# Two masked attentions in a decoder kernel: both transposes of a step ahead of its value products

## The chip, the cores and the metric

The kernel runs on one core of one Trainium2 chip. The metric is the device time of one execution in microseconds (us), the median of several runs.

## The reference

The reference is a decoder of two layers on x of shape (8, 128, 512) in float32, six blocks one after the other, each with a residual and a layer norm: attention with 32 heads, a linear cross attention, a linear layer with adapters, a state space block, a cross attention with 16 heads of 4 members, and a routed linear layer. The change touches the two softmax attentions. Cut to what matters:

```python
# first: 32 heads of 16
scores = jnp.einsum('bhqd,bhkd->bhqk', q, k) / jnp.sqrt(jnp.float32(D_K))
attn = jax.nn.softmax(scores, axis=-1)
out = jnp.einsum('bhqk,bhkd->bhqd', attn, v)
...
# second: 16 heads of 4 members of 8, softmax over the keys for each member
scores = jnp.einsum('bhqdm,bhkdm->bhqkm', qh, kh) / math.sqrt(dk)
weights = jax.nn.softmax(scores, axis=3)
out = jnp.einsum('bhqkm,bhkdm->bhqdm', weights, vh)
```

## The kernel before

The blocks follow one another, with a barrier between them. Each engine has its own queue, written by hand with semaphores; an engine runs its queue in order. Both attentions have the same build: a loop over pairs of batch rows, three passes of a loop (`run`, L322 and L1748) and a last pass written out apart. In a pass a *unit* is one bank of 128 x 512 scores, four heads (or the four members of a head) side by side, with keys that are masked by zeros so that one product gives all four. The first attention has 16 units to a pass, the second 32 (`NU`).

A unit goes through these hands: TensorE writes its scores to one of four banks (`scores`, L565 and L2045). VectorE takes the maximum of each row (L490, L1942) and subtracts it (L492, L1944). ScalarE takes the exponential into `probs`, which has two places (L428, L1863). TensorE transposes the four 128 x 128 blocks into one of two banks (`turn`, L573 and L2053, through `transposes`, L530 and L2011), after a wait for the exponential. ScalarE copies them to `probsT`, four deep in the first attention and eight in the second (L425, L1860). TensorE multiplies them with the values, and with ones for the sums of the rows: 32 small products of 32 columns each (`values`, L577 and L2057, products at L589 and L2069). These run in the tile form 128*32; the transposes run in 128*128, the scores in 128*128 in the first attention and in 64*128 in the second. After every fourth of the products of a pass, ScalarE copies the result out (`copy_sums`), VectorE takes the reciprocal of the sums (`invert`, L481 and L1933) and GpSimd divides and splits the result in a high and a low part (`divide_and_split`).

TensorE's loop over k is the place of the change. With i = 2k, a step issues the scores of units i and i + 1, the transposes of unit i - 2, the products of step k - `LAG` (2 in the first attention, 3 in the second), and the transposes of unit i - 1. In step i = `NU`, the first without scores, the transposes of the next pair's input follow (`enter_next`); then come the steps with products alone, and then the next pair's projections (`project_next`) and the output product of this pair.

VectorE's loop takes the units one by one. Behind the subtraction of some even units it has a reciprocal: units 10 and 14 in the first attention, 16 and 24 in the second. In the second attention two normalisations of the next pair (`normalize`, L210) stand behind unit 16 as well, in the loop's passes alone. In the last pass VectorE has the statistics of six earlier rows (`norm.gather`, L194) ahead of units 2 to 7.

Of the kernel before, what the change touches and what calls it, by code (L numbers as in the profile page):

```python
# [31 lines left out]
def nth(turn, per, k, given=0):  # L32

    return turn * per + k + 1 + given
# [238 lines left out]
def attention0(nc, c, t, res, norm, x, w_attn, later):  # L273
# [5 lines left out]
    with ExitStack() as s:  # L279
# [23 lines left out]
        NU = 16  # L303
# [45 lines left out]
        with nc.Block() as block:  # L349

            @block.sync
            def _(sp):
                sp.dma_start(xin[:, :, :], x[0:2, :, :].rearrange("b t d -> t b d")).then_inc(x_in, 16)
                for i, name in enumerate(ORDER):
                    sp.dma_start(raw[i][:, :, :], w_attn["qkvo".index(name)].rearrange("(k p) n -> p k n", p=P))\
                        .then_inc(w_in[i], 16)
                sp.dma_start(res[:, :, :], x.rearrange("b t d -> t b d")).then_inc(res_in, 16)

                def load(n):
                    sp.dma_start(xin[:, :, :], x[at(n * 2, 2), :, :].rearrange("b t d -> t b d")).then_inc(x_in, 16)  # L360

                ring_s.wait_taken(sp, None, ("x", 1))
                load(1)
                with sp.Fori(0, PAIRS - 2) as it:
                    ring_s.wait_taken(sp, it, ("x", 1))
                    load(it + 2)
                later.issue(sp)
                sp.wait_ge(res_in, 16)
# [154 lines left out]
            @block.tensor  # L523
            def _(pe):
                pe.sem_inc(ring_s.filled, SPARE)

                def transposes(src, ring, it, use):
                    bank = ring.to_fill(pe, it, use)
                    for k in range(KT):
                        ins = nc.tensor.transpose(bank[:, k * P:(k + 1) * P], src[:, k * P:(k + 1) * P], t["ident"][:, :])  # L530
                    ins.then_inc(ring.filled, 1)

                def both(h, lo, j, k):
                    return h[:, k, j * P:(j + 1) * P], lo[:, k, j * P:(j + 1) * P]

                def enter(it, n):
                    pe.wait_ge(x_in, nth(n, 1, 0) * 16)
                    for j in range(2):
                        transposes(xin[:, j], ring_s, it, ("x", j))

                def project(it, n):
                    ring_s.wait_taken(pe, it, ("x", 1))
                    for i, name in enumerate("kq"):
                        if it is None:
                            pe.wait_ge(w_lo, i + 1)
                        for half in range(2):
                            bank = ring_a.to_fill(pe, it, (name, half))
                            for e in range(2):
                                cols = slice((2 * half + e) * P, (2 * half + e + 1) * P)
                                ins = split_products(nc, bank[:, e * 2 * P:(e + 1) * 2 * P],  # L550
                                                     [(wh[name][:, k, cols], wl[name][:, k, cols]) for k in range(KT)],
                                                     [(xh[:, k, :], xl[:, k, :]) for k in range(KT)])
                            ins.then_inc(ring_a.filled, 1)
                    if it is None:
                        pe.wait_ge(w_lo, 3)
                    for j in range(2):
                        bank = ring_a.to_fill(pe, it, ("v", j))
                        split_products(nc, bank[:, :], [both(xh, xl, j, k) for k in range(KT)],
                                       [(wh["v"][:, k], wl["v"][:, k]) for k in range(KT)]).then_inc(ring_a.filled, 1)

                def attend(it, enter_next, project_next):
                    pe.wait_ge(km_ready, nth(it, 4, 3))

                    pe.wait_ge(ring_a.freed, nth(it, NU + 6, 5, 2))
                    def scores(i):  # L565
                        j, u = divmod(i, 8)
                        e, r = divmod(u, 2)
                        toks = slice(j * P, (j + 1) * P)
                        nc.tensor.matmul(ring_s.value(it, i)[1][:, :].rearrange("p (h k) -> p h k", h=4),
                                         qz[:, r, e, toks], km[:, :, e, toks], start=True, stop=True)\  # L570
                            .then_inc(ring_s.filled, 1)

                    def turn(n):  # L573
                        pe.wait_ge(probs_ready, nth(it, NU, n, 2))
                        transposes(probs[:, n % 2], ring_a, it, n)

                    def values(p):  # L577

                        j, e = divmod(p, KT)
                        if p % 2 == 0:  # L580
                            ring_o.to_fill(pe, it, p // 2)
                        bank = ring_o.tiles[p // 2 % 2]
                        ring_a.wait_taken(pe, it, 2 * p + 1)
                        for m in range(2):
                            for kind in range(2):
                                for strip in range(4):
                                    r, h = strip // 2, 2 * (strip % 2) + m
                                    place = kind * 2 * P + (e % 2) * P
                                    ins = nc.tensor.matmul(  # L589
                                        bank[32 * strip:32 * strip + 32, place:place + P],  # L590
                                        member[:, m] if kind else va[:, j, 8 * e + 4 * r + h],
                                        probsT[:, (2 * p + r) % DEEP, h * P:(h + 1) * P],
                                        start=p % 2 == 0 and m == 0 and kind == 0, stop=True, skip_group_check=True)
                        ins.then_inc(pv_done, 1)

                    for k in range(NU // 2 + LAG):
                        i = 2 * k
                        if i < NU:
                            ring_s.to_fill(pe, it, i + 1)
                            scores(i)  # L600
                            scores(i + 1)
                        if 2 <= i <= NU:
                            turn(i - 2)
                        if k >= LAG:
                            values(k - LAG)
                        if 2 <= i <= NU:
                            turn(i - 1)
                        if i == NU:
                            enter_next()
                    project_next()  # L610
                    pe.wait_ge(w_lo, 4)
                    for j in range(2):
                        pe.wait_ge(o_lo, nth(it, 4, 2 * j + 1, 2))
                        bank = ring_s.to_fill(pe, it, ("out", j))
                        split_products(nc, bank[:, :], [both(oh, ol, j, k) for k in range(KT)],
                                       [(wh["o"][:, k], wl["o"][:, k]) for k in range(KT)]).then_inc(ring_s.filled, 1)

                enter(None, 0)
                project(None, 0)
                run(pe, enter, project, attend, last_enter=lambda: pe.sem_inc(ring_s.filled, SKIPPED))  # L620


# [1065 lines left out]
def attention1(nc, c, t, res, norm, ctx, w_qkv, w_oT, b_o, small, later):  # L1688
# [5 lines left out]
    with ExitStack() as s:  # L1694
# [32 lines left out]
        NU = 2 * H1  # L1727
# [47 lines left out]
        with nc.Block() as block:  # L1775
# [229 lines left out]
            def _(pe):  # L2005
# [35 lines left out]
                def attend(it, enter_next, project_next):  # L2041
# [11 lines left out]
                    def turn(n):  # L2053
                        pe.wait_ge(probs_ready, nth(it, NU, n, 2))
                        transposes(probs[:, n % 2], ring_a, it, n)
# [20 lines left out]
                    for k in range(NU // 2 + LAG):  # L2076
                        i = 2 * k
                        if i < NU:
                            ring_s.to_fill(pe, it, i + 1)
                            scores(i)  # L2080
                            scores(i + 1)
                        if 2 <= i <= NU:
                            turn(i - 2)
                        if k >= LAG:
                            values(k - LAG)
                        if 2 <= i <= NU:
                            turn(i - 1)
                        if i == NU:
                            enter_next()
                    project_next()  # L2090
# [9 lines left out]
                for f in range(FOLDS):  # L2100
                    i, k = divmod(f, KT)
# [304 lines left out]
```

## Time and profile before

| what | value |
|---|---|
| median of 3 runs | 2258.0 us (2257.96 to 2258.77) |
| the profiled execution | 2255.66 us |
| its span | 2253.9 us |
| TensorE busy | 2111.6 us, 94% |
| VectorE busy | 1609.2 us, 71% |
| ScalarE busy | 1178.5 us, 52% |
| GpSimd busy | 942.6 us, 42% |

The span runs from the first to the last instruction of the profiled execution; what is left of its time lies around it. An engine's busy time is the sum of its instructions over the whole program, where different blocks have different limits. In the rows of the timeline, a matmul's length includes the way through the array, so that instructions overlap; the pitch of two starts says more than a length.

### The profile page before, as it was taken

To read this page: it belongs to the slowest core of one execution; us is meant where nothing else is said; L and a number is where in the kernel's file an instruction comes from. 1 tells how busy PE (TensorE), PEld (TensorE's weight loads), DVE (VectorE), ACT (ScalarE), POOL (GpSimd) and SP (SyncE) were. 2 spreads that over 40 slices of the span, in tenths; PEclk is the share of its full clock that TensorE was granted. 3 is DMA by queue.
4 is the path that set the end of the run, shared out by engine and by line. 5 is a ranking of instruction groups with operands and counts; after the bars stand their busy time and mean duration, and the time that the engine had idled before them with its cause. 6 is when DMAs were issued, how large, how long until landed. Compare 5 with 4: busy or idle time off the path is not lost. (4 is left out here: it accounts for less than half of the span.)

```text
span 2253.9 us, 43097 instructions
## 1 busy us (share of the span) xinstructions
PE 2111.6 (94%) x14464; PEld 1656.7 (74%) x14464; DVE 1609.2 (71%) x2310; ACT 1178.5 (52%) x1719; POOL 942.6 (42%) x683
## 2 busy tenths in 40 slices
PE   7999787999999999999999999999999769999977
PEld 5777665778877877878877877877887666775656
DVE  5556757886687588588588588578678467678677
ACT  4444413674575475376376267367356226566541
POOL 1111122584485386188178178168348310111021
PEclk9999988999999999999999999999999889999988
DMA  3000202111011011011012011011001020010001
GB/s 131 10 19 0 61 1 69 51 58 38 29 58 38 15 57 52 14 46 64 0 58 67 0 44 57 23 43 55 17 30 39 1 98 1 11 44 2 1 2 38
DMA packets 39445, 81.35 MB, mean 36 GB/s; under 512 B 8712, under 2 KB 10376, under 8 KB 39368
## 3 DMA queue, kind: packets, MB, share of 16 engines
q1 hardware_dynamic: 39288, 80.01, 10.6%
q8 instruction: 54, 0.88, 0.2%
q0 software_dynamic: 80, 0.26, 0.1%
q14 instruction: 23, 0.19, 0.0%
HBM read 77.37 MB, written 2.88 MB: 36 GB/s over the span
## 5 line engine op out<-in xcount | busy, mean ns | idle before, releaser
L1364 DVE SCALAR_TENSOR_TENSOR m_conv<-m_x,m_par,m_conv 128x508 f32<-128x508 f32 (+2 forms) x384 | 283.8, 739 | 25.6 <-ACT m_conv L1232 3.6
L1205 POOL TENSOR_TENSOR m_yg<-m_yg,m_gate 128x512 f32 (+1 forms) x128 | 220.4, 1722 | 127.4 <-ACT m_gate L1320 106.2
L1450 DVE TENSOR_TENSOR m_decay<-m_decay,m_cb 128x1024 f32<-128x1024 f32 x128 | 223.6, 1747 | 69.8 <-ACT m_decay L1308 69.8
L222 PE MATMUL m_x<-m_x_high,m_wih 128*128 128x512 f32 x512 | 221.0, 432 | 4.4 <-DVE m_conv L1364 4.4
L1478 DVE TENSOR_TENSOR m_ygl<-m_yg,m_ygh 128x512 fp32r<-128x512 f32 x128 | 88.9, 695 | 180.7 <-ACT m_ygh L1225 179.8
L1308 ACT ACTIVATE m_decay<-m_decay 128x1024 f32<-128x1024 f32 x128 | 136.0, 1062 | 144.1 <-DVE m_decay L1459 143.5
L1225 ACT ACTIVATE m_ygh<-m_yg 128x512 fp32r<-128x512 f32 x128 | 80.5, 629 | 241.8 <-PE m_y L222 233.2
L1178 POOL TENSOR_TENSOR m_wil<-m_raw_in,m_wih 128x1024 fp32r<-128x1024 f32 x64 | 206.5, 3228 | 0.0
L222 PE MATMUL m_y<-m_woh,m_ygh 128*128 128x512 f32 x512 | 202.7, 396 | 2.0 <-DVE m_ygl L1478 1.4
L222 PE MATMUL m_x<-m_x_high,m_wil 128*128 128x512 f32 x512 | 201.5, 394 | 0.0
L222 PE MATMUL m_x<-m_x_low,m_wih 128*128 128x512 f32 x512 | 200.3, 391 | 0.0
L222 PE MATMUL m_y<-m_woh,m_ygl 128*128 128x512 f32 x512 | 200.1, 391 | 0.0
L222 PE MATMUL m_y<-m_wol,m_ygh 128*128 128x512 f32 x512 | 200.1, 391 | 0.0
L222 PE MATMUL m_g<-m_x_high,m_wih 128*128 128x512 f32 x512 | 199.2, 389 | 0.0
L222 PE MATMUL m_g<-m_x_low,m_wih 128*128 128x512 f32 x512 | 199.2, 389 | 0.0
L222 PE MATMUL m_g<-m_x_high,m_wil 128*128 128x512 f32 x512 | 199.1, 389 | 0.0
L1211 POOL TENSOR_TENSOR m_squares<-m_squares,m_gate 128x512 f32<-128x512 f32 x128 | 165.7, 1295 | 10.0
L1459 DVE TENSOR_SCALAR m_decay<-m_d 128x1024 f32<-128x1024 f32 x128 | 155.8, 1217 | 5.6 <-DVE m_cb L1376 5.6
L1178 POOL TENSOR_TENSOR m_ygl<-m_raw_bc,m_ygh 128x512 fp32r<-128x512 f32 x16 | 20.2, 1285 | 317.2 <-ACT m_ygh L1225 317.2
L1208 POOL TENSOR_TENSOR m_gate<-m_yg 128x512 f32 (+1 forms) x128 | 133.2, 1041 | 18.8 <-POOL m_yg L1205 7.4
L1765 POOL TENSOR_TENSOR c_mixer<-c_sums 128x256 f32<-128x256 f32 x16 | 11.9, 741 | 297.8 <-DVE c_sums L1933 297.8
L1636 PE MATMUL m_y<-m_decay,m_xdt 128*64 128x128 f32 x2048 | 127.2, 277 | 4.9 <-DVE m_decay L1450 4.9
(377 smaller groups left out, 5234.4 us busy)
## 6 DMA issues: line engine op xcount, KB each, us to landing
m_raw_in<-in_w_chunks SPq DMA_DIRECT2D x64, 512.0 KB, 3.3
m_raw_out<-in_w_out SPq DMA_DIRECT2D x64, 256.0 KB, 3.5
a_raw<-in_w_attn SPq DMA_DIRECT2D x4, 1024.0 KB, 10.4
m_raw_bc<-in_w_bc SPq DMA_DIRECT2D x8, 512.0 KB, 3.9
a_xin<-in_x SPq DMA_DIRECT2D x4, 512.0 KB, 3.8
res<-in_x SPq DMA_DIRECT2D x1, 2048.0 KB, 17.9
l_cin<-in_ctx SPq DMA_DIRECT2D x8, 256.0 KB, 2.7
m_diff_s<-cs_parts SPq DMA_DIRECT2D x128, 6.0 KB
```

Of the source, the lines that this page charges most:

```text
L222: ins = nc.tensor.matmul(out, a, b, start=first and k == 0 and m == 0, stop=last and k == n - 1 and m == 2)
L1178: nc.gpsimd.tensor_tensor(dst, src, high_part.bitcast(F32), ALU.subtract).then_inc(done, 1)
L1205: nc.gpsimd.tensor_tensor(y, y, gate[:, i, half], ALU.mult).then_inc(gated, 1)
L1208: nc.gpsimd.tensor_tensor(gate[:, i, half], y, y, ALU.mult).then_inc(squared, 1)
L1211: nc.gpsimd.tensor_tensor(sums, sums, gate[:, i, half], ALU.add).then_inc(summed, 1)
L1225: nc.scalar.activation(dst, src, ACT.Copy, scale=scale).then_inc(done, 1)
L1308: nc.scalar.activation(decay[:, half], decay[:, half], ACT.Exp).then_inc(decayed, 1)
L1364: ins = nc.vector.scalar_tensor_tensor(out=acc[:, :, d:], in0=bank[:, :, :P - d], scalar=taps(TAPS - 1 - d), in1=acc[:, :, d:], op0=ALU.mu ...
L1450: nc.vector.tensor_tensor(decay[:, half], decay[:, half], cb[:, 4 * half:4 * half + 4, :].rearrange("p b l -> p (b l)").unsqueeze(1) .to_b ...
L1459: nc.vector.tensor_scalar(decay[:, half].rearrange("p h n -> p (h n)"), bank[:, :], 0.0, None, ALU.min).then_inc(ring_d.freed, 1)
L1478: nc.vector.tensor_tensor(ygl[m][:, :, :], yg[:, 4 * m:4 * m + 4, b * P:(b + 1) * P], ygh[m][:, :, :].bitcast(F32), ALU.subtract).then_inc ...
L1636: ins = nc.tensor.matmul(bank[h * HD:(h + 1) * HD, cols], xdt[:, half, b, h * HD:(h + 1) * HD], decay[:, half, h, cols], start=True, stop= ...
```

## The change

In both attentions the second group of transposes of a step moves from behind the value products to ahead of them. Both groups then follow the scores, each with its own wait, and the products follow both. In step i = `NU` the products then stand between the last transposes and `enter_next`. Nothing else differs.

```diff
@@ -601,10 +601,9 @@
                             scores(i + 1)
                         if 2 <= i <= NU:
                             turn(i - 2)
+                            turn(i - 1)
                         if k >= LAG:
                             values(k - LAG)
-                        if 2 <= i <= NU:
-                            turn(i - 1)
                         if i == NU:
                             enter_next()
                     project_next()
@@ -2081,10 +2080,9 @@
                             scores(i + 1)
                         if 2 <= i <= NU:
                             turn(i - 2)
+                            turn(i - 1)
                         if k >= LAG:
                             values(k - LAG)
-                        if 2 <= i <= NU:
-                            turn(i - 1)
                         if i == NU:
                             enter_next()
                     project_next()
```

## Rows read from the trace of the kernel before

**Rows 1.** The page: the span, and each engine's busy time, share and instructions.

```profile
span 2253.9 us, 43097 instructions
...
PE 2111.6 (94%) x14464; PEld 1656.7 (74%) x14464; DVE 1609.2 (71%) x2310; ACT 1178.5 (52%) x1719; POOL 942.6 (42%) x683
```

**Rows 2.** Busy time in one pass of the second attention: length, then each engine's.

```profile
core 0: us, PE busy (x) PEld busy (x) DVE busy (x) ACT busy (x) POOL busy (x), PEclk, DMA share, GB/s
2036.11:2116.72 80.61, 76.64 (x866) 53.42 (x865) 58.41 (x82) 49.80 (x92) 9.95 (x14) 1.00 0.01 2
```

**Rows 3.** Timeline, TensorE, one step of the second attention: start, length, instruction, idle before.

```profile
2053.77 1.13 PE L2049 MATMUL c_bank<-c_km,c_qz 64*128 64x512 f32 x4
2054.83 0.66 PE L2011 MATMUL c_bank<-ident,c_work 128*128 128x128 f32 x4
2055.42 0.42 PE L2069 MATMUL c_bank<-c_work,c_va 128*32 128x128 f32 x8
...
2056.43 0.66 PE L2011 MATMUL c_bank<-ident,c_work 128*128 128x128 f32 x4
2057.01 1.13 PE L2049 MATMUL c_bank<-c_km,c_qz 64*128 64x512 f32 x4
```

**Rows 4.** Timeline, VectorE's even maximum and ScalarE's odd exponential of that step.

```profile
2054.93 0.69 DVE L1942 TENSOR_REDUCE c_peak<-c_bank 128x4 f32<-128x512 f32 x1 [0.51 <-PE c_bank L2049]
...
2057.70 0.63 ACT L1863 ACTIVATE c_work<-c_work 128x512 f32<-128x512 f32 x1
```

**Rows 5.** Timeline, second attention, units 16 and 17, and the next reciprocal's wait.

```profile
2062.75 0.99 DVE L210 TENSOR_SCALAR c_xin<-res,norm_mv,norm_rstd 128x512 f32 x2
2063.66 1.75 DVE L1933 RECIPROCAL c_sums<-c_bank 128x256 f32<-128x256 f32 x1
2065.33 0.63 DVE L1942 TENSOR_REDUCE c_peak<-c_bank 128x4 f32<-128x512 f32 x1
...
2066.72 0.63 ACT L1863 ACTIVATE c_work<-c_work 128x512 f32<-128x512 f32 x1 [2.50 <-DVE c_work L1944]
...
2065.16 0.43 PE L2069 MATMUL c_bank<-c_work,c_va 128*32 128x128 f32 x8
...
2067.40 0.66 PE L2011 MATMUL c_bank<-ident,c_work 128*128 128x128 f32 x4 [1.16 <-ACT c_work L1863]
...
2080.70 0.66 PE L2011 MATMUL c_bank<-ident,c_work 128*128 128x128 f32 x4 [0.25 <-ACT c_work L1863]
```

**Rows 6.** Timeline, first attention, end of the second pass.

```profile
114.07 0.66 PE L530 MATMUL a_bank<-ident,a_probs 128*128 128x128 f32 x4
114.56 1.88 PE L569 MATMUL a_bank<-a_km,a_qz 128*128 128x512 f32 x4
116.28 0.60 PE L530 MATMUL a_bank<-ident,a_probs 128*128 128x128 f32 x4
116.81 0.43 PE L589 MATMUL a_bank<-a_probsT,a_va 128*32 128x128 f32 x8
...
117.82 1.09 PE L530 MATMUL a_bank<-ident,a_probs 128*128 128x128 f32 x8
...
120.69 0.66 PE L530 MATMUL a_bank<-ident,a_probs 128*128 128x128 f32 x4 [0.44 <-ACT a_probs L428]
121.18 1.04 PE L530 MATMUL a_bank<-ident,a_xin 128*128 128x128 f32 x8
...
123.17 1.22 DVE L459 TENSOR_TENSOR a_xl<-a_bank,a_xh 128x512 fp32r<-128x512 f32 x2
...
124.52 0.38 PE L222 MATMUL a_bank<-a_xh,a_wh_k 128*128 128x256 f32 x1 [1.29 <-DVE a_xl L459]
```

**Rows 7.** Timeline, TensorE, second attention, end of the third pass.

```profile
2084.53 1.13 PE L2049 MATMUL c_bank<-c_km,c_qz 64*128 64x512 f32 x4
...
2089.99 1.04 PE L2011 MATMUL c_bank<-ident,c_xin 128*128 128x128 f32 x8
```

**Rows 8.** Timeline, TensorE, second attention, odd transposes early in the last pass.

```profile
2129.00 0.66 PE L2011 MATMUL c_bank<-ident,c_work 128*128 128x128 f32 x4 [0.25 <-ACT c_work L1863]
```

## The prediction, made before the changed kernel was built

> **What bounds the kernel now.** I read the page first, for the share of each engine, then one stretch of the changed attention, then its instructions in order of time. The page says TensorE: 94% of the span [rows 1]. The second attention says so too: one loop pass of 80.61 us has TensorE busy for 76.64 and VectorE for 58.41 [rows 2]. But busy time says nothing about slack, so the timeline decides. Names used below: a step is one turn of the loop over k; its scores are for units i and i+1, its transposes for the units of the step before, "even" and "odd". Products are the value products.
>
> In a settled step of the second attention TensorE runs without a gap: scores to transposes 1.06 us, transposes to products 0.59, products to transposes 1.01, transposes to scores 0.58, in all 3.24 [rows 3]. VectorE and ScalarE follow behind: from the start of the scores the even unit's maximum starts 1.16 later and the odd unit's exponential 3.93 later [rows 4]. An exponential's start comes 0.68 before the transposes that wait for it [rows 5]. So the odd probabilities can be turned at 3.93 + 0.68 = 4.61 after their scores began. Before the change they are asked for at 3.24 + 1.06 + 0.59 + 1.01 = 5.90. The difference, 1.29, is the cover that the products give. That it is used shows where VectorE is held up: between the even unit's subtraction and the odd unit's maximum stand two normalisations and a reciprocal, so that the odd maximum starts at 2065.33 and not at 2062.75, 2.58 late; products to odd transposes takes 2.24 there (2065.16 to 2067.40) and not 1.01, a loss of 1.23. At the next reciprocal, 1.67 late (2063.66 to 2065.33 is the pitch of one), the idle time is 0.25 where it was 1.16 at the first, so the loss is some 0.32 [rows 5].
>
> **The change, part by part.** No instruction is added, removed or altered, and no queue but TensorE's has another order. The odd unit's four transposes move ahead of 32 products; its wait for the odd exponential moves with them, and behind that wait now stand the products, the next scores and, in the last step with transposes, the next pair's entry. The products wait for copies of transposes of the step before, which are early in either order; the pace of the two banks for transposes is no tighter than ScalarE's copy, which each needs anyway. I cost these at nothing.
>
> 1. *Form changes, second attention.* Eight transposes in a row take 1.09 where four take 0.66, so the second four cost 0.43 [rows 6]. Alone between products and scores they cost 0.58 [rows 3]. The step becomes 1.06 + 0.43 + 0.59 + 1.01 = 3.09, 0.15 less: one change of tile form in four is gone. The price of products followed by scores isn't in the trace; the nearest row is products followed by transposes, 1.01, also a change of form. I take that; 0.1 either way is my bound.
> 2. *Form changes, first attention.* Its scores and transposes have one form. Transposes behind products cost 0.49 up to the scores, those behind scores 0.53 up to the products [rows 6]. Of the 0.49, 0.06 over 0.43 is the start behind the products, and the scores take it over when they stand there. Step 0.49 + 1.72 + 0.53 + 1.01 = 3.75 before and, with the 0.06 moved, 3.75 after. Gain nothing.
> 3. *Cover gone, second attention.* After the change the odd transposes are due at 3.09 + 1.06 + 0.43 = 4.58, and ready at 4.61: slack goes from 1.29 to nothing. The step settles at (4.61 + 0.59 + 1.01) / 2 = 3.11, as the odd exponential, its transposes, the products and the scores after next now make a ring of two steps. Gain 0.14 in each of the 13 steps with products between scores: -1.8 a pass. Every lateness of VectorE between the two units now lands whole on TensorE: 2.58 + 1.67 = 4.25 in place of 1.23 + 0.32 = 1.55, +2.7. What is late next is the scores, so VectorE's backlog clears, but TensorE gets nothing back.
> 4. *Start of a pass, second attention.* VectorE begins behind. The first odd transposes to stand ahead of products wait; between 0 and one run of products (1.01). I take 0.5.
> 5. *End of a pass, second attention.* Before, the next pair's transposes start 5.46 after the last scores (2084.53 to 2089.99) [rows 7]. After, 4.61 + 0.59 + 1.01 = 6.21: +0.75, and what follows them is unchanged.
>
> A loop pass: -1.8 + 2.7 + 0.5 + 0.75 = +2.15, three times +6.45. The last pass has six statistics on VectorE in its first steps; there TensorE already waits for probabilities (0.25 at 2129.00 [rows 8]), so the shift by a run of products is paid in full once, +1.0; two reciprocals without normalisations, 3.3 for 0.6, +2.7; steps -1.8; no entry, +0. In all +1.9.
>
> 6. *First attention.* The last odd transposes stand at 120.69, 6.13 after their scores at 114.56 [rows 6], with a reciprocal in the way. In mid pass the same lateness meets a deadline of 3.75 + 1.72 + 0.06 + 0.43 = 5.96: +0.2 at the one other reciprocal inside the steps. At the end products(6) come between transposes(15) and the entry: 120.69 + 0.53 + 1.01 = 122.23 for 121.18, +1.05. Projection waits for the split of the entry, which stood behind a reciprocal until 123.17 [rows 6]; so part of the 1.05 is hidden. Ends 0 and 1.05, I take 0.45. A loop pass +0.65, three times +1.95. The last pass: the statistics once +1.0, reciprocal +0.2, products 0.1 later at the end: +1.3.
>
> Sum: 6.45 + 1.9 + 1.95 + 1.3 = +11.6. The profiled execution lasts 2255.66 with a span of 2253.9; the median of the runs is 2258.0, 2.3 more. I set the sum on the median: 2269.6.
>
> **The rivals.**
> (A) *Faster: the cover was not needed.* The odd probabilities come as early as asked and stalls stay as they are; then 52 steps give 0.15 each, -7.8, 2250. For it: the four links of rows 3. Against: 4.61 against 4.58, and the 2.24 of rows 5, where even the old place was too early. It decides at a readiness 1.3 us earlier than rows 4 and 5 give. The Trainium skill, "TensorEngine Tiling (Array Packing)", section Key Properties, says that a change of tiling mode drains TensorE; by that rule alone, four changes becoming three in 52 steps and none saved in the first attention, this rival is the result. The trace agrees with the rule (0.58 where the form changes, 0.49 where it stays), but what it saves is not what ends last.
> (B) *No change.* VectorE catches up between reciprocals, so stalls stay at 1.55 and the starts cost nothing: second attention (-1.8 + 0.75) x 4 = -4.2, first attention's ends +2.3: 2256. Against: idle time of VectorE in a step falls with the step, so there is less to catch up with.
> (C) *Much slower.* Products to scores costs more than products to transposes, 0.16 more as a second change of form: 52 x 0.16 = 8.3 on top, 2278. Nothing in the rows speaks for it.
> (D) *The order doesn't change the work on the chip*: 2258. TensorE runs its queue in order in every row, so hardly.
>
> **How the numbers follow.** Forecast 0.74, A 0.07, B 0.12, C 0.06, D 0.01. Range: the bounds of 1, 4 and 6 take the forecast's case from about 2264 to 2276; reaching toward C and half way to B gives 2261 to 2278. A measurement here tells about 0.2%, 4.5 us, from no change. Slower 0.80 (forecast and C), same 0.13 (B and D), faster 0.07 (A).
>
> **What would show it.** Right: settled steps of 3.11 us in the second attention and 3.75 in the first; odd transposes that wait some 2.5 and 1.6 us for the exponential at the reciprocals; an idle time of TensorE of about 2 us ahead of transposes(15) in the first attention; entry 6.2 after the last scores. Wrong: steps of 3.24 still (part 1 fails), waits at the reciprocals as before (part 3 fails), or projection of the first attention starting a whole 1.05 later (part 6). A settled step under 3.05 would break the ring of part 3.

## The result, and the profile after

The changed kernel takes 2276.8 us (median of 4 runs, 2276.51 to 2282.55), the kernel before 2257.98 beside it: a ratio of 1.0093 [1.008, 1.0105], slower by 18.8 us where 11.6 was forecast. The page of the profiled execution, for [rows 1]:

```profile
span 2280.8 us, 43079 instructions
...
PE 2124.6 (93%) x14464; PEld 1667.2 (73%) x14464; DVE 1611.5 (71%) x2310; ACT 1176.0 (52%) x1719; POOL 943.1 (41%) x683
```

TensorE issues as many instructions as before and yet is busy for 13.0 us more, with a lower share. This execution is the longest of the four. The changed kernel was profiled a second time beside the experiments (`c0_after` below: 2276.69, span 2274.9), which stands near the median; the accounts are made with that one. The busy time of engines in its passes, for [rows 2]: one pass of the first attention, its four passes' sum, then the four of the second (each sum line closes one answer; behind the dots lie passes of the same kind):

```profile
core 0: us, PE busy (x) PEld busy (x) DVE busy (x) ACT busy (x) POOL busy (x), PEclk, DMA share, GB/s
92.69:150.17 57.48, 54.42 (x506) 40.68 (x505) 33.24 (x44) 24.83 (x46) 7.43 (x12) 1.00 0.05 18
...
sum 206.69, PE 194.22 PEld 141.42 DVE 129.06 ACT 93.28 POOL 26.00; mean PE 48.56 PEld 35.36 DVE 32.27 ACT 23.32 POOL 6.50
...
1878.54:1964.16 85.62, 78.95 (x866) 55.10 (x865) 59.15 (x82) 49.35 (x92) 9.95 (x14) 0.96 0.03 8
1964.16:2049.92 85.76, 78.70 (x865) 55.26 (x864) 58.70 (x82) 49.29 (x92) 9.90 (x14) 0.96 0.09 29
2049.92:2134.49 84.57, 77.19 (x866) 54.11 (x865) 58.69 (x82) 49.34 (x92) 9.95 (x14) 0.98 0.01 2
2134.49:2195.34 60.85, 52.50 (x706) 31.96 (x705) 51.52 (x75) 37.94 (x68) 5.62 (x9) 0.97 0.01 2
sum 316.80, PE 287.34 PEld 196.42 DVE 228.07 ACT 185.92 POOL 35.42; mean PE 71.83 PEld 49.11 DVE 57.02 ACT 46.48 POOL 8.85
...
1996.40:1999.90 3.50, 3.42 (x38) 2.61 (x40) 1.91 (x3) 2.25 (x4) 0.45 (x1) 0.51 0.00 0
```

The same view of the kernel before gives 201.44 for the first attention and 302.67 for the second (81.61, 81.56, 80.61, 58.89). So of 21.0 us between the spans, 5.25 lie in the first attention, 14.13 in the second and 1.6 elsewhere (0.67 ahead of the first, -0.32 between the two, 1.27 behind the last). Note PEclk: VectorE's and ScalarE's busy times are within 2 us of those of before in each, but TensorE's clock in the passes of the second attention isn't 1.00 (before: 0.98 in the first two passes, 1.00 in the two others). The last row cuts out one such stretch: 3.5 us at 0.51, the lower of its two levels (1.2 of 2.4 GHz). Such a stretch, some 3.4 us long each time, is called a *spell* below.

The settled steps and the first reciprocal of the third pass, TensorE's timeline (start, length, instruction, idle before), for [rows 3] and [rows 5]; then three rows of the second reciprocal, and the last scores and the entry, for [rows 7]:

```profile
2072.20 1.13 PE L2048 MATMUL c_bank<-c_km,c_qz 64*128 64x512 f32 x4
2073.26 1.19 PE L2010 MATMUL c_bank<-ident,c_work 128*128 128x128 f32 x8
2074.38 0.43 PE L2068 MATMUL c_bank<-c_work,c_va 128*32 128x128 f32 x8
...
2075.39 1.13 PE L2048 MATMUL c_bank<-c_km,c_qz 64*128 64x512 f32 x4
...
2078.48 1.13 PE L2048 MATMUL c_bank<-c_km,c_qz 64*128 64x512 f32 x4
2079.54 0.66 PE L2010 MATMUL c_bank<-ident,c_work 128*128 128x128 f32 x4
2082.60 0.65 PE L2010 MATMUL c_bank<-ident,c_work 128*128 128x128 f32 x4 [2.40 <-ACT c_work L1862]
2083.18 0.42 PE L2068 MATMUL c_bank<-c_work,c_va 128*32 128x128 f32 x8
...
2084.20 1.13 PE L2048 MATMUL c_bank<-c_km,c_qz 64*128 64x512 f32 x4
...
2094.64 0.66 PE L2010 MATMUL c_bank<-ident,c_work 128*128 128x128 f32 x4
2096.78 0.65 PE L2010 MATMUL c_bank<-ident,c_work 128*128 128x128 f32 x4 [1.49 <-ACT c_work L1862]
2097.37 0.43 PE L2068 MATMUL c_bank<-c_work,c_va 128*32 128x128 f32 x8
...
2101.47 1.13 PE L2048 MATMUL c_bank<-c_km,c_qz 64*128 64x512 f32 x4
...
2107.75 1.09 PE L2010 MATMUL c_bank<-ident,c_xin 128*128 128x128 f32 x8
```

A step lasts 3.19 or 3.09, 3.14 on the mean (2072.20 to 2078.48 in two). Products to scores is 1.01 (2074.38 to 2075.39). At the first reciprocal, even transposes to products takes 3.64 and at the second 2.73, where a settled step has 1.02 to 1.12: 2.62 and 1.71 over the 1.02. TensorE stands in the middle of each, between two groups of transposes. The entry starts 6.28 behind the last scores (5.46 before).

What comes behind the same wait in the second pass, same execution:

```profile
1993.42 0.66 PE L2010 MATMUL c_bank<-ident,c_work 128*128 128x128 f32 x4
1996.48 1.11 PE L2010 MATMUL c_bank<-ident,c_work 128*128 128x128 f32 x4 [2.40 <-ACT c_work L1862]
1997.53 0.66 PE L2068 MATMUL c_bank<-c_work,c_va 128*32 128x128 f32 x8
...
1999.39 1.36 PE L2048 MATMUL c_bank<-c_km,c_qz 64*128 64x512 f32 x4
```

Same wait, but the four transposes behind it take 1.11 for 0.65, and the scores come 2.91 behind them (1996.48 to 1999.39) and not 1.60 (2082.60 to 2084.20). That is the stretch at 0.51. From the scores ahead of the wait to the second scores behind it the second pass takes 10.36 (1992.36 to 2002.72) and the third 8.81 (2078.48 to 2087.29): the spell costs 1.55.

The third pass isn't free of the lower clock either. It has a spell at its start, in the row of `c0_after` below; the kernel before has one at the start of its first and second pass (second row: the second pass):

```profile
2054.60:2058.00 3.40, 3.40 (x10) 1.57 (x11) 2.14 (x4) 2.25 (x4) 0.00 (x0) 0.51 0.00 0
```

```profile
1960.20:1963.60 3.40, 3.40 (x14) 1.96 (x12) 2.99 (x6) 2.49 (x6) 0.00 (x0) 0.51 0.00 0
```

In all, the second attention of `c0_after` has six spells, two behind waits of 2.40 and four at the starts of passes; the kernel before has two, both at starts. In the two passes just shown, the waits ahead of the spell at the start are the same, 1.27 and 0.60.

The end of the second pass of the first attention, in the execution with a span of 2280.8, for [rows 6]:

```profile
121.46 0.66 PE L530 MATMUL a_bank<-ident,a_probs 128*128 128x128 f32 x4
123.96 0.65 PE L530 MATMUL a_bank<-ident,a_probs 128*128 128x128 f32 x4 [1.85 <-ACT a_probs L428]
124.55 0.43 PE L589 MATMUL a_bank<-a_probsT,a_va 128*32 128x128 f32 x8
...
126.04 1.97 PE L530 MATMUL a_bank<-ident,a_xin 128*128 128x128 f32 x8
...
129.50 0.38 PE L222 MATMUL a_bank<-a_xh,a_wh_k 128*128 128x256 f32 x1 [0.27 <-DVE a_xl L459]
```

TensorE waits 1.85 in the last step, as forecast. Behind it the entry's transposes take 1.97 where [rows 6] have 1.04: the lower clock again, in each of the loop's passes of this execution (58.46, 58.68, 58.94). In `c0_after` it isn't there: 57.48 at a clock of 1.00. Three successive scores in mid pass there (timeline, second pass):

```profile
109.11 1.98 PE L569 MATMUL a_bank<-a_km,a_qz 128*128 128x512 f32 x4
...
112.91 1.98 PE L569 MATMUL a_bank<-a_km,a_qz 128*128 128x512 f32 x4
...
117.01 1.98 PE L569 MATMUL a_bank<-a_km,a_qz 128*128 128x512 f32 x4
```

A settled step is 3.80; the one with the reciprocal in mid pass is 4.10.

### The profile page after: what moved, and what is told of

Same layout as the page of the kernel before. It is cut to its first block and busy times, and to the rows that moved or that the text cites. A ratio compares the mean times of both kernels' runs of the same rounds, so it can differ in the third digit from the quotient of the medians.

```text
span 2280.8 us, 43079 instructions
## 1 busy us (share of the span) xinstructions
PE 2124.6 (93%) x14464; PEld 1667.2 (73%) x14464; DVE 1611.5 (71%) x2310; ACT 1176.0 (52%) x1719; POOL 943.1 (41%) x683
## 5 line engine op out<-in xcount | busy, mean ns | idle before, releaser
L1207 POOL TENSOR_TENSOR m_gate<-m_yg 128x512 f32 (+1 forms) x128 | 133.4, 1042 | 18.8 <-POOL m_yg L1204 7.3
```

What stands on the lines that cost most here:

```text
L1207: nc.gpsimd.tensor_tensor(gate[:, i, half], y, y, ALU.mult).then_inc(squared, 1)
```

## The experiments

**The changed kernel again, and each half alone.** `c0_after` is the changed kernel as it is; `e1_first_only` and `e2_second_only` make the change in one attention:

```diff
                             turn(i - 2)
+                            turn(i - 1)
                         if k >= LAG:
                             values(k - LAG)
-                        if 2 <= i <= NU:
-                            turn(i - 1)
```

> The changed kernel again, on the chip of the next two, with a profile of another execution: theory 1 (lost cover; a longer idle spell is often, not always, followed by 3.4 us of half the granted clock) expects 2276 to 2279, with such spells behind the waits of the first attention's last steps and of the second's first reciprocals in most passes but not all, and passes without one some 1.3 (first) and 1.0 (second) us shorter than passes with one.

> The change in the first attention alone. Theory 1 (the value products were the cover of the odd unit's exponential; without it TensorE waits, and in the longer waits its granted clock falls for the work behind them): the order alone gives +3.3 us by the prediction's terms, the spells of lower clock behind the wait of the last step up to 1.7 us in each of three passes more, so 2262 to 2267. Theory 2 (the order alone, the lower clock is a chance of the one profiled execution): 2261. Theory 3 (products followed by scores is dear by itself, in every step): settled steps well over 3.75 us, and the loss spread over the steps and not at the ends.

> The change in the second attention alone. Theory 1: +8.4 us by the prediction's terms and 0 to 5 more from spells of lower clock, so 2266 to 2271, with settled steps of 3.10 to 3.15 us and waits of 2.6 and 1.7 us at the two reciprocals of a loop pass. Theory 2: 2266. Theory 3: steps at or over 3.24 us. The two halves together should give what the whole change gives, some 19 us.

`c0_after`: 2277.07, ratio 1.0095 [1.008, 1.0111]. First alone: 2263.19 (2261.3 to 2266.76), 1.0032 [1.0021, 1.0044], 6.3 over the 2256.88 beside it. Second alone: 2272.28, 1.0067 [1.0051, 1.0084], 15.4. Both halves lose, the second more. The sum, 21.7, is two to three us over the whole (18.8 and 19.6). In the first attention the number of passes with a spell varies: two of three in the profile of `e1_first_only` (58.76, 58.88, 57.49), none in `c0_after`. The two come to 2.6, which would be the excess if that profile is typical.

**The last step left as it was.** `e3_last_step` turns early in all steps but the one at i = `NU`:

```diff
                             turn(i - 2)
+                            if i < NU:
+                                turn(i - 1)
                         if k >= LAG:
                             values(k - LAG)
-                        if 2 <= i <= NU:
+                        if i == NU:
                             turn(i - 1)
```

> The change in all steps but the last with transposes (i = NU), which keeps the order of before. Theory 1: in the first attention the wait of some 2 us ahead of the last odd transposes is covered again by products, and the lower clock behind it goes with it: its passes are back within 0.5 us of before; in the second attention the entry comes 0.8 us earlier in three passes. In all 6 to 10 us less than the whole change: 2267 to 2271. Theory 2: 0.45 x 3 + 0.75 x 3 = 3.6 less, 2273. Theory 3: nothing changes, 2277.

2269.55, 1.0053 [1.0036, 1.007]. The first attention's second pass is 56.91, so of the 1.22 by which 57.48 is over 56.26, 0.57 belongs to the last step and 0.65 to the steps in mid pass. In the second attention one pass shows no lower clock and lasts 82.43, the two others 84.74 and 84.86 with one spell at the start and one at the first reciprocal: a pair costs 2.3 to 2.4. The one without:

```profile
1963.60:2046.03 82.43, 75.58 (x866) 53.45 (x865) 58.61 (x82) 49.17 (x92) 9.93 (x14) 1.00 0.10 30
```

**The wait filled with work.** `e4_fill` is the changed kernel with 16 transposes, into the bank that the late ones fill next, between the two groups of the first attention's last step. `e8_fill_both` does so in both attentions, in the second with 16 and 12 at the two reciprocals (steps 9 and 13). `e4_fill` transposes probabilities that are already there, `e8_fill_both` the identity; the cut below is from the latter. Each wait stays; TensorE is idle for less of it.

```diff
+                    def fill(n, times):
+                        bank = ring_a.to_fill(pe, it, n)
+                        for k in range(times):
+                            nc.tensor.transpose(bank[:, k % KT * P:(k % KT + 1) * P], t["ident"][:, :], t["ident"][:, :])
...
                             turn(i - 2)
+                            if k in FILL:
+                                fill(i - 1, FILL[k])
+                            turn(i - 1)
```

> The whole change, and in the first attention's last step with transposes 16 transposes more, of probabilities already there, into the bank that the last odd transposes overwrite; at the 0.107 us pitch they take 1.7 us of a wait of 2.1, so they should delay nothing. They leave the wait for the exponential as it is and take away TensorE's idleness alone. Theory 1: the granted clock stays up behind them, the next pair's transposes take 0.97 us and not 1.90, and each of three passes gets 1 to 2 us shorter: 2271 to 2274. Theory 2 (the wait alone costs): the same as the whole change, 2277, or a little more.

> The whole change, with transposes of the identity in the waits for the odd exponential: 16 in the first attention's last step with transposes, 16 and 12 in the second attention's steps with a reciprocal (1.7 of 2.1, 1.7 of 2.6 and 1.3 of 1.7 us at a 0.107 us pitch). The waits stay, TensorE's idleness goes. Theory 1: no half clock in these places, first attention's passes 57.4 us, second's 84.6 with the spell at their start and 83.5 without; 4 to 7 us less than the changed kernel, so 2270 to 2273. Theory 2 (the lower clock comes by chance and costs nothing on the path): as the changed kernel.

`e4_fill`: 2277.26, 1.0087 [1.0071, 1.0104]; nothing gained over the changed kernel. Its passes, 57.42 at a clock of 1.00, are those of `c0_after` without a spell (57.48): there was nothing left to gain, as a typical execution has none there. `e8_fill_both`: 2271.69, 1.0065 [1.005, 1.008], 5.4 less than `c0_after` on the same chip. Its second and third pass of the second attention, and a step at the first reciprocal, by windows; then the timeline of that step:

```profile
1963.22:2046.34 83.12, 78.86 (x894) 56.51 (x893) 58.60 (x82) 49.24 (x92) 9.94 (x14) 1.00 0.09 30
2046.34:2129.84 83.50, 80.11 (x894) 57.44 (x893) 58.79 (x82) 49.34 (x92) 9.96 (x14) 0.98 0.01 1
...
1994.00:1999.00 5.00, 4.49 (x80) 3.20 (x80) 4.07 (x7) 3.57 (x7) 0.83 (x2) 1.00 0.00 0
```

```profile
1991.52 0.66 PE L2017 MATMUL c_bank<-ident,c_work 128*128 128x128 f32 x4
1992.02 1.91 PE L2062 MATMUL c_bank<-ident 128*128 128x128 f32 x16
1994.51 0.66 PE L2017 MATMUL c_bank<-ident,c_work 128*128 128x128 f32 x4 [0.58 <-ACT c_work L1869]
1995.09 0.42 PE L2080 MATMUL c_bank<-c_work,c_va 128*32 128x128 f32 x8
```

Even transposes to products still takes 3.57 (1991.52 to 1995.09), so the wait is whole, though all but 0.58 of it is filled; but the clock behind it is 1.00 in all three passes (the 0.98 of the third is a spell at its start). Unfilled, in the five profiled executions that have these waits of 2.40 (the changed kernel twice, `e2_second_only`, `e3_last_step`, `e4_fill`), 12 of 15 are followed by a spell. What the kernel loses is thus two things: the waits themselves, and in most passes the lower clock behind them. Of the 5.4 us, the two spells gone from behind the waits are 3.1. Spells at the starts of passes cost 1.1 here and 3.1 in `c0_after`: that part, 2.0, lies where nothing was filled, and no run shows why.

**Reciprocals made short.** `e5_narrow_before` is the kernel before with the reciprocal over 8 columns in place of 256; `e6_narrow_after` is the changed kernel with the same edit. Both leave out the division by the sums, so they serve for the time alone.

```diff
-   nc.vector.reciprocal(sums[:, q % 2, 2 * P:], ring_o.tiles[q % 2][:, 2 * P:])
+   nc.vector.reciprocal(sums[:, q % 2, 2 * P:2 * P + 8], ring_o.tiles[q % 2][:, 2 * P:2 * P + 8])
...
-            den = sums[:, q % 2, 2 * P:]
+            den = sums[:, q % 2, 0:2 * P]
```

> The kernel before with reciprocals of 8 columns in place of 256 in both attentions; the division then multiplies by a tile that is there already, so the division by the sums is left out. VectorE's late spells of 1.67 us go, the two normalisations (0.9 us) stay. Theory 1: in the old order the products covered most of them, so little is won: the stalls of 1.23 and 0.32 us of a second attention's pass, the half microsecond at the first's end and some microseconds of the divisions behind the last passes: 2246 to 2252. It is the yardstick of the next run.

> The changed kernel with the same narrow reciprocals (the division by the sums is left out). Theory 1: with VectorE's late spells gone, most of the change's loss goes; what stays is the start of a pass (0.9), the normalisations (0.9) and the end (0.8) of three passes of the second attention, 0.3 a pass of the first, and 1.0 in each last pass, less 0.11 for each of 52 steps: 3 to 8 us over the kernel before with narrow reciprocals, not 19. Theory 3 (products followed by scores, or the order by itself, is dear): still 15 us or more over it.

2242.47 (0.9941 [0.9924, 0.9957]) and 2248.6 (0.9963 [0.9949, 0.9977]). With the reciprocal's lateness gone the change costs 6.1 us and no longer 19. The waits of TensorE for the exponential in the second attention (us in total, times, longest) say the same, `e5_narrow_before` first:

```profile
PE c_bank L2011 <- ACT c_work L1863: 10.4, 16, 1.3
```

```profile
PE c_bank L2010 <- ACT c_work L1862: 17.0, 23, 1.4
```

In `c0_after` that line reads 27.4 with a longest of 2.4, in the kernel before 14.7. The difference that the change makes falls from 12.7 to 6.6. That `e5_narrow_before` came out below 2246, the low end of what was expected of it, shows that reciprocals cost the kernel before more than the two stalls of [rows 5].

**Early only where it fits.** `e7_mixed` keeps the old place in steps 3, 9, 13 and 16 of the second attention (start of the pass, the two reciprocals, the last step) and turns early in the others; the first attention is as before.

```diff
+        APART = (3, 9, 13, 16)
...
+                            if k not in APART:
+                                turn(i - 1)
                         if k >= LAG:
                             values(k - LAG)
-                        if 2 <= i <= NU:
+                        if 2 <= i <= NU and k in APART:
                             turn(i - 1)
```

> The first attention as before; in the second the odd transposes go ahead of the products in all steps but four: the first with products, the two behind a reciprocal, the last with transposes (k = 3, 9, 13, 16), which keep the order of before. Theory 1: the products cover where VectorE is late, the merged steps save 0.11 us each (3.13 for 3.24): ten of them in four passes, 4.4 us less than before, 2252 to 2255. Theory 3 (the new order costs in every step): no better than before. If a step's slack, once spent by the merged steps, is missing at the reciprocals of the kept steps (their waits then longer than 1.23 and 0.32 us), the gain is less: 2256 to 2260.

2260.66 (2259.45 to 2263.47), 1.0016 [1.0007, 1.0025]: it wins nothing. Step 9 and the early step behind it:

```profile
2066.69 0.43 PE L2070 MATMUL c_bank<-c_work,c_va 128*32 128x128 f32 x8
...
2069.10 0.66 PE L2012 MATMUL c_bank<-ident,c_work 128*128 128x128 f32 x4 [1.32 <-ACT c_work L1864]
2069.68 1.13 PE L2050 MATMUL c_bank<-c_km,c_qz 64*128 64x512 f32 x4
2070.74 0.66 PE L2012 MATMUL c_bank<-ident,c_work 128*128 128x128 f32 x4
2071.82 0.65 PE L2012 MATMUL c_bank<-ident,c_work 128*128 128x128 f32 x4 [0.42 <-ACT c_work L1864]
2072.40 0.43 PE L2070 MATMUL c_bank<-c_work,c_va 128*32 128x128 f32 x8
```

The kept step takes 2.41 from products to odd transposes, as the one before does (2.24), and the early step behind it takes 1.66 from even transposes to products, not 1.02: VectorE hasn't caught up, and the rest of its lateness is paid there. In a pass, steps 9, 10, 13 and 14 lose 1.2 against the kernel before and the other early ones give back 0.8.

**The cover fitted to the lateness.** So: early only ahead of the first reciprocal (`e9_early_steps`), the kernel before with its two normalisations five units later, so that they don't meet the reciprocal (`e10_norm_apart`), and both (`e11_both`); all in the second attention alone.

```diff
+        APART = (3, 9, 10, 11, 12, 13, 14, 15, 16)
...
-                        if i == NU // 2 and not isinstance(it, int):
+                        if i == NU // 2 + 5 and not isinstance(it, int):
```

> The kernel before, with the odd transposes ahead of the products in five steps of the second attention's pass alone (k = 4 to 8, after the start has settled and before the first reciprocal). Theory 1 (the step's cover is spent by merging and comes back only slowly): the five steps save 0.11 us each, the first reciprocal's wait grows by 0.16 as in the run with ten merged steps, and no step behind a reciprocal pays: 0.4 us a pass, 1.5 in all, 2255 to 2257 where the kernel before stands at 2257. Theory 3 (the order costs by itself): slower than before.

> The kernel before, with the two normalisations of the next pair on VectorE moved from behind unit 16, where the reciprocal stands too, to behind unit 21. Theory 1: one late spell of 2.58 us against a cover of 1.29 becomes two, 1.67 and some 0.9, of which the second fits under the cover: the wait of 1.23 us at the first reciprocal shrinks to 0.3 to 0.4 in three passes, 2.5 us less than before. Rival (lateness adds up until VectorE has caught up, and five units are too few): no gain.

> Both of the last two together: if they do not meet, 0.4 us a pass of the second attention and 0.85 in three of them, 3 to 4.5 us less than before; the merged steps spend the cover that the reciprocal at unit 16 then needs, so the wait there should be 0.16 to 0.3 us longer than with the normalisations moved alone.

`e9_early_steps`: 2257.56, 0.9999 [0.999, 1.0008]; a pass at full clock 80.18 for 80.61, but the last pass 59.48 for 58.89, where VectorE's statistics make it late. `e10_norm_apart`: 2255.45, 0.9994 [0.9985, 1.0003]; a pass at full clock 79.70. Neither differs from the kernel before by what can be told. `e11_both`: 2252.97 (2251.62 to 2254.84), 0.9981 [0.9972, 0.999], the only version here that beats both kernels at full work, by 4.2 us. First the reciprocal of `e10_norm_apart`, then two passes of `e11_both`:

```profile
2065.12 0.42 PE L2069 MATMUL c_bank<-c_work,c_va 128*32 128x128 f32 x8
...
2066.45 0.66 PE L2011 MATMUL c_bank<-ident,c_work 128*128 128x128 f32 x4 [0.25 <-ACT c_work L1863]
```

```profile
1954.25:2033.53 79.28, 76.08 (x866) 53.44 (x865) 58.28 (x82) 49.34 (x92) 9.92 (x14) 1.00 0.09 32
2033.53:2112.81 79.28, 76.08 (x865) 53.55 (x864) 58.28 (x82) 49.36 (x92) 9.93 (x14) 1.00 0.01 2
```

Without the normalisations in the way, products to odd transposes is 1.33 and not 2.24: the products cover all of a lone reciprocal but 0.32. And in `e11_both` no pass has the lower clock in its steps; that part of its gain was not aimed at.

## Where the prediction was right, and where it was wrong

| term | forecast | measured |
|---|---|---|
| settled step, second attention | 3.11 | 3.14 |
| products to scores | 1.01 | 1.01 |
| lost at the two reciprocals | 2.58, 1.67 | 2.62, 1.71 |
| loop pass, second attention, clock at 1.00 | +2.15 | +2.64 (82.43 of `e3_last_step` and 0.82 of the end, 83.25, for 80.61) |
| last pass, second attention | +1.9 | +1.96 |
| settled step, first attention | 3.75 | 3.80 |
| loop pass, first attention | +0.65 | +1.22 (57.48 for 56.26) |
| last pass, first attention | +1.3 | +1.58 (34.14 for 32.56) |
| lower clock, second attention | no term | +4.2 |
| the whole | +11.6 | +18.8 in the medians, +21.0 in the spans |

**The mechanism held.** The value products were the cover of the odd unit's exponential (part 3). Taken away, both latenesses of VectorE land whole on TensorE, at the sizes forecast, and shortening the reciprocal takes most of the loss back (6.1 for 19). The gain put down to one change of tile form fewer is there: 3.24 becomes 3.14, and where the early place is used only ahead of the reciprocal, a pass is 0.43 shorter. In the first attention, where no change of form goes, a step gets no shorter (3.75 becomes 3.80).

**The step that failed is the sum, which took every duration at full clock.** Parts 3 and 4 put a wait of TensorE at its length and what follows at its old cost. But behind 12 of 15 waits of 2.40 the clock fell to its lower level, and such a spell costs 1.55 on top of the wait. In the second attention of `c0_after` the four passes are 316.80, and three at 83.25 with a last of 60.85 would be 310.60, so 6.2 is the lower clock; the kernel before has 302.67 against 3 x 80.61 + 58.89 = 300.72, 1.95 already. The net, 4.2, is the largest part of the 9.4 by which the span's growth was underestimated. 3.1 of it stands behind the waits at the first reciprocals, and there `e8_fill_both` shows the cause: work in the wait, the wait as long, and the clock stays up. The other 1.1 comes from spells at the starts of passes, four for two, with the same waits ahead of them; its cause isn't shown. The kernel before warned of it: two of its own passes are 81.61 and 81.56 with a spell each, the third, of [rows 2], 80.61, and the forecast was read from the third alone. The Trainium skill, "TensorE: Matmul & The Clock Gate", section Why this matters for your kernels, advises against long idle gaps between bursts of matmuls, as the clock falls back. The traces agree in direction, but the length alone doesn't decide: the same wait of 2.40 was followed by 0.51 in one pass and by full clock in another.

**Part 6 was undersized.** I took 0.2 for the mid pass and 0.45 for the end; `e3_last_step` gives 0.65 and 0.57. At the end about half of the products' 1.05 is hidden, as taken. In mid pass the reciprocal takes 0.30 (4.10 for 3.80), for 0.2; the other 0.35 is the step, which I held at 3.75: scores behind products cost 0.05 a step more than the row behind transposes told. With the last pass that is 5.25 for 3.25, 2.0 more.

**The rest.** The clean pass of the second attention is 0.49 over its forecast, 1.5 in three. Nearly all of it is the steps: in the pass of 82.43 the settled ones last 3.13, 0.12 less than before and not 0.14, and only twelve lie between scores, as the thirteenth is already part of the 0.75 for the end (part 5); that is 1.4 for 1.8. The entry stands 0.82 later, for 0.75. The start costs 0.53 (a step of 3.66), for 0.5, the middle of its bounds. The remaining 1.6 lies outside the passes: the second attention starts anywhere between 1872.94 and 1876.07 in six profiles of kernels that are alike up to there (the kernel before, `e2_second_only`, `e7_mixed` and the last three), so it need not come from the change. Then 4.2 + 2.0 + 1.5 + 0.1 (last pass) + 1.6 = 9.4.

**The rivals.** Rival A, that the cover wasn't needed, falls with the waits of 2.40 and 1.49; one change of tile form fewer saves some 0.12 a step and loses the cover. Rival B falls since the waits grew from 14.7 to 27.4. Rival C falls: products to scores is 1.01. Its 2278 is near the time measured, but for another reason. Rival D falls with the 18.8 us, far outside the interval of no change.

**What stays open.** Why the clock falls behind a wait in one pass and not in the next, at the same length of wait; why the starts of passes have spells in four of four passes of `c0_after`, two of four of the kernel before and none of `e11_both`, where the waits ahead are the same; and whether the passes of the first attention with a spell make up the two to three us by which the halves sum to more than the whole.

## What to carry to other kernels

Work that stands between a result and its next use on an in-order queue is cover. Before it moves, take from the timeline when the operand is ready and when it is asked for, not for the settled step alone but at each place where the producer is late; a saving per step is worth less than a lateness that was hidden. Price a new wait on TensorE with what the clock may do behind it, and look whether passes of the same loop already differ for that reason.

## What the runs showed of the hardware

A wait of 2.40 us inside a stretch where TensorE is otherwise busy was followed by some 3.4 us at the lower clock (0.51 or 0.52 of full speed in `c0_after`) in two of three passes of `c0_after` and in 12 of 15 over five profiled executions; none of the 15 waits of 1.49 or 1.50 us in the same passes was. Transposes of a constant, issued in the wait, kept the clock at 1.00 behind it in each of the three passes of `e8_fill_both` and cost no time of their own in these passes (even transposes to products 3.57 for 3.64); in the last pass, where the wait is 1.4, the step with 16 of them is 0.13 longer.
